# Edge stream of a graph layer: finds interleaved with gathers under the same fill, and sides chosen for three columns per chain

### What is the reference?

```python
h = (x_flat @ W_gat).reshape(M, HEADS, NUM_EXPERTS)          # M = 16384 nodes
a_src = (h * att_src).sum(-1)
a_dst = (h * att_dst).sum(-1)
e = leaky_relu(a_src[src] + a_dst[dst], negative_slope=0.2)   # src, dst: edges and loops
e_max = segment_max(e, dst)
ee = exp(e - e_max[dst])
denom = segment_sum(ee, dst)
alpha = ee / (denom[dst] + 1e-16)
agg = segment_sum(h[src] * alpha[:, :, None], dst)
```

### What was edited?

Two parts. On GpSimd, `find` now handles one column, with a fill ahead of it as ahead of each gather, and stands among the gathers of a chunk (behind the gathers 6 and 13, and behind the last one in the last 24 chunks) and no longer behind all of them. On the other engines, the 12 columns of a chunk are handed over in four groups of three where there were six pairs: TensorE fills three of the six banks per signal (24 matmuls, before 16), VectorE chooses sides of three columns in one chain of five predicated copies and one copy, and ScalarE's waits are set to the new counts. Of the four groups one is taken ahead of the wait for `s_ex`, before it was two of six pairs.

```diff
-PAIRS = PC // 2
+WIDE = 3
+TAKES = PC // WIDE
...
+            def rest_then():
+                nonlocal count
+                if count:
+                    pool.wait_ge(s_rest, count)
+                nc.gpsimd.memset(rest[:], 0.0).then_inc(s_rest, 1)
+                count += 1
...
-            def find(count):
-                for t in range(node, node + count):
-                    pool.indirect_dma_start(out=gone[:, t:t + 1], ...
+            def find():
+                nonlocal node
+                if node < TILES:
+                    rest_then()
+                    pool.indirect_dma_start(out=gone[:, node:node + 1], ...
+                    node += 1
...
                 for k in range(GC):
-                    if n or k:
-                        pool.wait_ge(s_rest, n * GC + k)
-                    nc.gpsimd.memset(rest[:], 0.0).then_inc(s_rest, 1)
+                    rest_then()
                     pool.indirect_dma_start(out=got[:, r, k, :], ...
+                    if n > LIST_AT and (k in (6, 13) or k == GC - 1 and n >= CHUNKS - 24):
+                        find()
...
-                if n > LIST_AT:
-                    count = 2 if n < CHUNKS - 24 else 3
-                    find(count)
-                    node += count
...
-                            pause(act, s_got_p, c * PAIRS + 6 + 2 * k, s_spent)
+                            pause(act, s_got_p, c * TAKES + TAKES + (0, 2, 3)[k], s_spent)
...
-            def pair(n, q, first=False):
-                if q % 2 == 0:
-                    pause(pe, s_pick, n * PICKS + q // 2 + 1, s_spent)
-                if not (first and q < BANKS // 2):
-                    pause(pe, s_taken, n * PAIRS + q - BANKS // 2 + 1, s_spent)
-                for c in range(2):
+            def pick_rows(n, q, first=False):
+                pause(pe, s_pick, n * PICKS + (WIDE * q + WIDE - 1) // 4 + 1, s_spent)
+                if not (first and q < 2):
+                    pause(pe, s_taken, n * TAKES + q - 1, s_spent)
+                for c in range(WIDE):
...
                     if r < pairs:
-                        pair(c + 1, 0)
-                        pair(c + 1, 1)
+                        pick_rows(c + 1, 0)
                     if with_experts:
                         expert(c, 0)
                         expert(c, 1)
                     if r < pairs:
-                        pair(c + 1, 2)
+                        pick_rows(c + 1, 1)
...
                         expert(c, 2)
                         expert(c, 3)
                     if r < pairs:
-                        pair(c + 1, 3)
-                        pair(c + 1, 4)
+                        pick_rows(c + 1, 2)
                     if with_experts:
                         output(c, 2)
                         output(c, 3)
                     if r < pairs:
-                        pair(c + 1, 5)
+                        pick_rows(c + 1, 3)
...
             def take(n, r, q):
-                pause(dve, s_got_p, n * PAIRS + q + 1, s_spent)
-                at = p_got[:, 2 * q % BANKS:2 * q % BANKS + 2]
+                pause(dve, s_got_p, n * TAKES + q + 1, s_spent)
+                at = p_got[:, WIDE * q % BANKS:WIDE * q % BANKS + WIDE]
...
-                        for q in range(0, 2):
+                        for q in range(0, 1):
                             take(c + 1, 1 - r, q)
                     pause(dve, s_ex, c + 1, s_spent)
...
-                        for q in range(2, PAIRS):
+                        for q in range(1, TAKES):
                             take(c + 1, 1 - r, q)
                         scores(1 - r)
```

More of the change, by code:

```diff
@@ L863, in _ @@
                                     in_offset=bass.IndirectOffsetOnAxis(ap=mem["first"][:, 0:1].bitcast(U32), axis=0)).then_inc(s_row0, 16)
-            node = 0
-            def find(count):
-                for t in range(node, node + count):
-                    pool.indirect_dma_start(out=gone[:, t:t + 1], out_offset=None, in_=listed.bitcast(I16).rearrange("(n one) -> n one", one=1),
-                                            in_offset=bass.IndirectOffsetOnAxis(ap=at_node[:, t:t + 1].bitcast(U32), axis=0)).then_inc(s_gone, 16)
+            count = 0
+            def rest_then():
[4 more added lines that the diff above has]
+                count += 1
+            node = 0
+            def find():
+                nonlocal node
+                if node < TILES:
+                    rest_then()
+                    pool.indirect_dma_start(out=gone[:, node:node + 1], out_offset=None, in_=listed.bitcast(I16).rearrange("(n one) -> n one", one=1),
+                                            in_offset=bass.IndirectOffsetOnAxis(ap=at_node[:, node:node + 1].bitcast(U32), axis=0)).then_inc(s_gone, 16)
+                    node += 1
             for n in range(CHUNKS):
@@ L874, in _ @@
                     pool.wait_ge(s_free[r], n // 2)
+                if n == LIST_AT + 1:
+                    pool.wait_ge(s_list_w, 16)
+                    pool.wait_ge(s_adr, 6)
                 for k in range(GC):
-                    if n or k:
-                        pool.wait_ge(s_rest, n * GC + k)
-                    nc.gpsimd.memset(rest[:], 0.0).then_inc(s_rest, 1)
+                    rest_then()
                     pool.indirect_dma_start(out=got[:, r, k, :], out_offset=None, in_=table_dram,
                                             in_offset=bass.IndirectOffsetOnAxis(ap=src[:, n, k:k + 1].bitcast(U32), axis=0)).then_inc(s_landed[r], 16)
+                    if n > LIST_AT and (k in (6, 13) or k == GC - 1 and n >= CHUNKS - 24):
+                        find()
                 if n == LIST_AT:
@@ L883, in _ @@
                     pool.dma_start(listed.bitcast(I16).rearrange("(p c) -> p c", p=P), moved[SHIFTS % 2]).then_inc(s_list_w, 16)
-                if n == LIST_AT + 1:
-                    pool.wait_ge(s_list_w, 16)
-                    pool.wait_ge(s_adr, 6)
-                if n > LIST_AT:
-                    count = 2 if n < CHUNKS - 24 else 3
-                    find(count)
-                    node += count
             assert node == TILES
@@ L911, in _ @@
                 if n >= PICKS:
-                    act.wait_ge(s_got_p, 2 * (n - PICKS) + 2)
+                    act.wait_ge(s_got_p, n - PICKS + 2)
                 picks(n + 1, n % PICKS, n % 2, n // 2 + 1)
@@ L966, in _ @@
             pe.transpose(p_node, steps[:, 1], C("ident")).then_inc(s_adr_p, 1)
-            def pair(n, q, first=False):
-                if q % 2 == 0:
-                    pause(pe, s_pick, n * PICKS + q // 2 + 1, s_spent)
-                if not (first and q < BANKS // 2):
-                    pause(pe, s_taken, n * PAIRS + q - BANKS // 2 + 1, s_spent)
-                for c in range(2):
-                    at = q % 2 * 2 + c
+            def pick_rows(n, q, first=False):
[3 more added lines that the diff above has]
+                for c in range(WIDE):
+                    column = WIDE * q + c
+                    at = column % 4
                     for k in range(BLOCKS):
                         for part in range(PARTS):
-                            mm = pe.matmul(p_got[:, (2 * q + c) % BANKS], pick[:, q // 2, k, at * P:at * P + P], parts[:, part, k],
+                            mm = pe.matmul(p_got[:, column % BANKS], pick[:, column // 4, k, at * P:at * P + P], parts[:, part, k],
                                            start=(k == 0 and part == 0), stop=(k == BLOCKS - 1 and part == PARTS - 1))
@@ L994, in _ @@
             pe.sem_inc(s_y, 1)
-            for q in range(PAIRS):
-                pair(0, q, True)
+            for q in range(TAKES):
+                pick_rows(0, q, True)
             pe.wait_ge(s_adr, 6)
@@ L1045, in take @@
             def take(n, r, q):
-                pause(dve, s_got_p, n * PAIRS + q + 1, s_spent)
-                at = p_got[:, 2 * q % BANKS:2 * q % BANKS + 2]
+                pause(dve, s_got_p, n * TAKES + q + 1, s_spent)
+                at = p_got[:, WIDE * q % BANKS:WIDE * q % BANKS + WIDE]
                 for b in range(SIDE_BITS - 1, -1, -1):
                     half = 16 << b
-                    ch.step(v.copy_predicated(at[:, :, 0:half], spread(bits[:, 2 * q:2 * q + 2, b], half), at[:, :, half:2 * half])); pause(dve, s_dve, ch.base + ch.n, s_spent)
-                ch.step(v.tensor_copy(got[:, r, GC + 2 * q:GC + 2 * q + 2, 0:16], at[:, :, 0:16])); ch.settle()
+                    ch.step(v.copy_predicated(at[:, :, 0:half], spread(bits[:, WIDE * q:WIDE * q + WIDE, b], half), at[:, :, half:2 * half])); pause(dve, s_dve, ch.base + ch.n, s_spent)
+                ch.step(v.tensor_copy(got[:, r, GC + WIDE * q:GC + WIDE * q + WIDE, 0:16], at[:, :, 0:16])); ch.settle()
                 dve.sem_inc(s_taken, 1)
@@ L1174, in _ @@
                 turn(i, listings=2 * i)
-            PER = 2 * (38 + 1 + (SIDE_BITS + 1) * PAIRS + 4)
+            PER = 2 * (38 + 1 + (SIDE_BITS + 1) * TAKES + 4)
```

### What did one profiled run look like?

How to read it: one execution, slowest core, us unless ns; L and a number is a source line. 1 busy time by engine, 2 the same in 40 slices (tenths; PEclk the granted TensorE clock), 3 DMA queues, 4 the chain that set the end, 5 groups by cost and what they waited for, 6 DMA issues and landing times. The chain is left out here.

```text
span 3572.2 us, 52300 instructions
## 1 busy us (share of the span) xinstructions
PE 2672.7 (75%) x12450; PEld 2121.2 (59%) x12450; DVE 2632.4 (74%) x7198; ACT 2118.0 (59%) x4084; POOL 2660.6 (74%) x3433
## 2 busy tenths in 40 slices
PE   2665666567888898988889988888888885077774
PEld 1444454456767677777777777776766664044442
DVE  8987888847777777767666676666666666698975
ACT  2665666555556566656665666565555552178884
POOL 7877775048888888888888888888888888655510
PEclk8777777778989899999999999999999988578896
DMA  2111110022121222122212221221221221211102
GB/s 73 23 25 25 25 26 18 14 51 54 43 53 47 52 61 55 49 51 56 54 47 54 57 54 43 56 54 43 56 54 43 54 49 26 85 49 52 28 1 48
DMA packets 172994, 161.36 MB, mean 45 GB/s; under 512 B 73128, under 2 KB 130888, under 8 KB 172104
## 3 DMA queue, kind: packets, MB, share of 16 engines
q1 hardware_dynamic: 108512, 127.47, 11.4%
q0 software_dynamic: 64240, 31.62, 6.7%
HBM read 107.49 MB, written 51.45 MB: 44 GB/s over the span
## 5 line engine op out<-in xcount | busy, mean ns | idle before, releaser
L977 PE MATMUL es_pgot<-parts,es_pick 128*128 128x512 f32 x6528 | 1654.2, 414 | 316.2 <-DVEq L1052 312.7
L977 PEld LDWEIGHTS es_pgot<-parts,es_pick 128*128 128x128 f32 x6528 | 1298.3, 202 | 609.5 <-issue 332.7
L879 POOL DMA_INDIRECT es_got<-node_table,late x1360 | 1338.7, 984 | 225.6 <-issue 215.1
L1050 DVE COPY_PREDICATED es_pgot<-es_bits,es_pgot 128x512 f32<-128x512 int32 (+4 forms) x2040 | 753.4, 369 | 376.8 <-DVE es_got L1051 78.6
L905 ACT ACTIVATE es_pick<-es_away,consts 128x512 fp32r<-128x512 f32 x816 | 521.5, 711 | 271.2 <-PE es_pgot L977 263.5
L299 POOL DMA_INDIRECT fr_ring<-in_emb,fr_rows x384 | 464.0, 1208 | 132.2 <-issue 116.4
L878 POOL MEMSET es_rest<- 128x320 f32 x1360 | 520.4, 383 | 35.4 <-DVEq L1160 34.7
L907 ACT ACTIVATE es_pick<-es_pick,consts 128x2048 fp32r<-128x2048 f32 x204 | 409.2, 2006 | 24.2
L1162 DVE TENSOR_TENSOR_SCAN es_st<-es_ex,es_st,es_msg 128x32 f32<-128x32 f32 x1088 | 211.0, 283 | 10.0
L515 DVE TENSOR_TENSOR fr_space<-fr_space 128x1024 f32<-128x1024 f32 x173 | 211.4, 1222 | 5.5 <-DVE fr_space L516 2.4
L516 DVE TENSOR_TENSOR fr_space<-fr_space 128x1024 f32<-128x1024 f32 x173 | 210.7, 1218 | 0.0
(11 more groups left out here) (367 smaller groups left out, 4068.3 us busy)
## 6 DMA issues: line engine op xcount, KB each, us to landing
es_away<-sorted_keys SPq DMA_DIRECT2D x204, 256.0 KB, 3.7
edge_states<-es_st SPq DMA_DIRECT2D x68, 384.0 KB
es_got<-node_table,late POOLq DMA_INDIRECT x1360
expert_outputs<-ex_y SPq DMA_DIRECT2D x64, 256.0 KB
bk_y<-expert_outputs SPq DMA_DIRECT2D x8, 2048.0 KB, 8.4
fr_ring<-in_emb,fr_rows POOLq DMA_INDIRECT x384, 2.4
out_dram<-h SPq DMA_DIRECT2D x4, 1024.0 KB, 5.1
late<-in_edges SPq DMA_DIRECT2D x1, 2048.0 KB, 9.0
```

Source lines behind the costliest of these rows:

```text
L879: pool.indirect_dma_start(out=got[:, r, k, :], out_offset=None, in_=table_dram, in_offset=bass.IndirectOffsetOnAxis(ap=src[:, n, k:k + 1]. ...
L977: mm = pe.matmul(p_got[:, (2 * q + c) % BANKS], pick[:, q // 2, k, at * P:at * P + P], parts[:, part, k], start=(k == 0 and part == 0), st ...
L1050: ch.step(v.copy_predicated(at[:, :, 0:half], spread(bits[:, 2 * q:2 * q + 2, b], half), at[:, :, half:2 * half])); pause(dve, s_dve, ch.b ...
```

### What were the times without the change?

| | busy in the whole span | busy in 1500 to 2000 us | busy in 2000 to 2500 us |
|---|---|---|---|
| TensorE matmul | 2672.7 us (75%) | 445.13 us | 433.39 us |
| VectorE | 2632.4 us (74%) | 346.22 us | 337.46 us |
| ScalarE | 2118.0 us (59%) | 309.49 us | 299.78 us |
| GpSimd | 2660.6 us (74%) | 440.01 us | 438.92 us |
| granted TensorE clock | 0.86 | 0.94 | 0.94 |

### Did it help?

Slower: a run takes 1.6% more time than it did.

The changed kernel takes 3635.43 us (median of 8 runs, 3631.1 to 3637.24), the kernel before 3577.33 us (median of 8 runs beside it). The ratio is 1.0163, 95% interval 1.0152 to 1.0174: slower by 58 us. The forecast was 3616 us, 3598 to 3642 us.

The account below looks back on a forecast made before the run. GpSimd was taken to bound the kernel from chunk 16 on. Its +33 us and a likeliest +5 us in the first chunks, on top of the kernel before (3577.33 us), gave 3616 us, range 3598 to 3642 us.

Parts of the forecast that it names:

- GpSimd sets the pace: From chunk 16 on GpSimd waits for nobody (1500 to 2500 us), so what is added there goes to the end.
- The fills cost 33 us: On GpSimd, 128 finds grow by 0.23 to 0.25 us, about 31 us; two finds ahead of the last gather add 3.
- The first 16 chunks: First 14 chunks: VectorE saves 4 us but waits 3 to 5 us more per chunk; -10 to +17 us, likeliest +5.
- the rival: On GpSimd, a find among gathers is slow of itself, 1.80 us; 3633 us for the finds' part alone; no chance given.
- The way to the other side: TensorE keeps its clock, VectorE's early saving empties GpSimd's 34.7 us, find issue overlaps fill: about 3570 us; chance faster 0.05.

### Why was the prediction right, and which term was missing?

The changed kernel is 58 us slower for two reasons of similar size. Some 32 us are the fills that each find now has ahead of it, on the engine that sets the pace; this was forecast. Some 25 us are indirect DMAs on that engine that became longer, nearly all because VectorE's four message products now run into their start in most chunks; this was not forecast. About 3 us come ahead of chunk 16.

**GpSimd sets the pace: right.** In the changed kernel GpSimd waits for no other engine in 1500 to 2500 us, and VectorE stands still 178.9 us ahead of the first step of its chunks (77.8 us before), while its chains of predicated copies became 109.8 us shorter in the whole kernel. With the groups of three alone the time stayed where it was: ratio 0.9992 (0.9983 to 1.0002).

**The fills cost 33 us: right.** A find with a fill ahead costs 0.23 to 0.25 us more than one without, since the fill takes 0.38 us and saves some 0.14 us of issue gap. The trace gives 48.3 - 18.5 = 29.8 us for the fills and 1.9 us for two finds that moved ahead of the last gather, 31.7 us. With the new places and fills of the finds alone, and pairs of columns on the other engines, the kernel took 3615.99 us, ratio 1.0108, 39 to 42 us more.

**The first 16 chunks, +5 us with -10 to +17 us around it: right in the main.** The forecast was that VectorE saves 4 us per chunk and waits 3 to 5 us more for TensorE; over 14 chunks these terms give -14 to +14 us with 0 in the middle, so the +5 us is an estimate that the terms do not give. The 16 chunks took about 3 us more, and GpSimd's wait for VectorE there stayed at 33.9 us (34.7 before), with VectorE 30.6 us less busy in 754 to 1290 us (374.82 us against 405.45). VectorE's saving went into waiting for TensorE, 79.4 us in place of 15.2, some 4 us per chunk where 3 to 5 were forecast. The timelines of VectorE and TensorE in the changed kernel show one such wait:

```profile
1032.69 0.21 DVE L1058 COPY es_got<-es_pgot 128x48 f32<-128x48 f32 x1
1038.21 2.95 DVE L1057 COPY_PREDICATED es_pgot<-es_bits,es_pgot 128x768 f32<-128x768 int32 x5 [5.31 <-PE es_pgot L986]
```

```profile
1029.55 13.95 PE L986 MATMUL es_pgot<-parts,es_pick 128*128 128x512 f32 x48 [6.39 <-DVEq L1059]
...
1044.15 5.70 PE L986 MATMUL es_pgot<-parts,es_pick 128*128 128x512 f32 x24
```

TensorE's last group of a chunk starts at 1029.55 us, when the second is taken, after 6.39 us without work; 48 matmuls take 13.95 us there, 24 that follow at once take 5.70. Had both halves gone at that pace, the 48 would take 11.4 us. The granted clock was 0.50 from 1029.55 to 1033 us, the level of 1.2 GHz, and 1.00 from 1036 us on, so TensorE does come to that group cold, as the forecast said. Of the 3 us only a part belongs to the groups of three: with the finds' part alone this stretch grew as much, with the groups of three alone it shrank by 2 us, so these small differences are not told apart. About 2 us are a wait that the diff moves: GpSimd now waits for the written list ahead of chunk 16 (2.64 us idle at 1292.47 us, 0.61 before) and no longer behind its gathers.

**No term for engines that meet: the missing step.** The sum took every indirect DMA to be as long as before, 0.95 us, so the forecast of 3616 us lacks about 20 us of the measured 3635. That the measured time still lies within the range is in part luck: the largest values of the terms that were named, 33 and 17 us, lead to 3628 us, and the rest of the range stands for nothing that was named.

The lacking part is that of the indirect DMAs that VectorE holds up. Since chunk 16 they took 32.6 us in all over 0.945 us each before and 57.4 us after (the held time), +24.8 us; of this the four message products make 22.7 us (16.9 to 39.6 us) and the scans behind them 1.9. A gather or find that starts 0.10 us ahead of the products takes 1.80 us, one that starts 0.36 us ahead takes 0.95 us, and each held one ends 0.82 to 0.83 us after the last product. The next indirect DMA then falls into the scans and takes mostly 0.13 us more, so that one hit costs about 1 us.

GpSimd goes in steps of 1.50 us, and VectorE starts a chunk when its gathers land, so the offset between them repeats in each chunk. Before, the products came 12.1 us behind VectorE's start of a chunk (2030.03 - 2017.91), and the offsets were mixed. With one chain of three columns ahead of them in place of two of two, they come 9.4 us behind it (2015.43 - 2006.02), and with every find a step of 1.50 us, they fall on the worst point in 41 of 52 chunks, among them the find behind the seventh gather (1.80 us in 22 cases). Neither part of the change does this alone: the held time was 35.9 us with the finds' part alone and 31.7 us with the groups of three alone.

Two runs show that this costs the time. With one more memset and its wait on VectorE, which moves the products about 0.3 us later, the held time fell to 14.4 us (the products' part to 3.6) and the kernel took 3592.92 us, ratio 1.0045 where the change has 1.0163. With the products where they were but a wait between each two, the find took 1.20 us in place of 1.80, and the kernel 3605.79 us, ratio 1.0076; the held ones ended 0.82 to 0.83 us after the first product and no longer after the fourth. That finds are slow because they stand among gathers, the rival, is refuted: with the finds' part alone, and with the products moved by the memset, they take 0.95 us in the same places.

This agrees with the Trainium skill, *SBUF — State Buffer*, section "Who interferes with whom": a VectorE instruction with two SBUF inputs contends with a GpSimd instruction that reads SBUF, and the products have two. The length of 1.80 us in place of 0.95 agrees with it, if an indirect DMA counts as an instruction that reads SBUF. The same section of the Trainium skill reports a probe in which `tensor_tensor`, the operation of the products, did not stall a DMA; for indirect DMAs this case measures the contrary. That it is the read of the indices, early in the indirect DMA, that is held, is what the offsets suggest; it is not shown, since no run here had its indices elsewhere.

**The way to the other side** (TensorE keeps its clock, the early waits of 34.7 us vanish, fills hide in the issue: 3570 us) fell at each point. The mean granted clock in 754 to 1290 us was 0.89 before and after, and TensorE started the last group of a chunk at 0.50 in the place shown above. The early waits stayed at 33.9 us. And with the finds at their new places but their fills taken away, the kernel took 3584.29 us, some 50 us less than the change: 31 us by the fills and 21 us by less held time.

### What carries over to other kernels?

Where one engine sets the pace with short steps and another starts each turn on its signal, their offset repeats, and an unlucky one is paid in every turn: look in the timeline for one instruction whose length has two values, and set it against what the other engine does at its start. Shortening the engine that is not the bottleneck can move such an offset to its worst point; before a change is judged, move it by a few tenths of a microsecond on the idle engine and see whether the time jumps (here 0.3 us of more work made the kernel some 40 us faster). Here a fill ahead of an instruction on the pacing engine was paid for in full (0.38 us) except for the part of the issue gap that it saved (0.14 us).

### What did the hardware show that was not expected?

- A run of four products of 128x128 fp32 with no wait between them (0.88 us) holds an indirect DMA as a whole: 1.80 us in place of 0.95. With a wait behind each, it is held by one alone: 1.20 us. In all seven traces a held one ends 0.82 to 0.83 us after the products, or the one product, that held it.
- Whether it is held is settled within the first 0.2 us of the indirect DMA: started 0.13 us or less ahead of the products it is held, while four that started 0.18 to 0.20 us ahead, in the run with the added memset, took 0.95 us. The 1.00 us at 0.28 us ahead fit the scans that stand ahead of the products.
- The scans of 128x32, also with two inputs in SBUF, cost an indirect DMA less: 0.05 us or nothing at many offsets, but 0.12 to 0.14 us in most cases 1.22 us into the run of sixteen, up to 0.50 us.
- VectorE's predicated copies of 128x768 and smaller, the largest part of its work, leave an indirect DMA at 0.94 to 0.97 us.
- A fill of 0.38 us on GpSimd shortens the gap ahead of the next indirect DMA from 0.31 to 0.17 us.
